# Second attention: where the second batch's normalisation stands among the first block's steps

### What is the reference?

```python
x = x + _L1_attn_ref(_layernorm(x, axis=-1), L1_attn_Wq, L1_attn_Wk, L1_attn_Wv, L1_attn_Wo)

def _L1_attn_ref(hidden_states, Wq, Wk, Wv, Wo):
    NH, NKV, D = (8, 4, 128)
    b, t, _ = hidden_states.shape          # 2, 1024
    q = (hidden_states @ Wq).reshape(b, t, NH, D).transpose(0, 2, 1, 3)
    k = (hidden_states @ Wk).reshape(b, t, NKV, D).transpose(0, 2, 1, 3)
    v = (hidden_states @ Wv).reshape(b, t, NKV, D).transpose(0, 2, 1, 3)
    ...
    q = q * cos + _rotate_half(q) * sin
    k = k * cos + _rotate_half(k) * sin
    ...
    attn = jnp.einsum('bhtd,bhsd->bhts', q, k) * scale
    attn = jnp.where(causal, -jnp.inf, attn)
    attn = jax.nn.softmax(attn, axis=-1)
    out = jnp.einsum('bhts,bhsd->bhtd', attn, v)
    return out.transpose(0, 2, 1, 3).reshape(b, t, NH * D) @ Wo
```

### Which lines change?

The second batch's inverse roots and offsets leave VectorE's prologue and stand at step (0, 0), block 0 and step 0; the first four scaled rows leave ScalarE's prologue for step (0, 1), the next four for (0, 3); the two transposes with their copies move from steps 1 to 4 of block 0 to steps 4 to 7. The projections of batch 1 that stood in block 0 move to block 1, which gets two more places for them, and keys and queries alternate with values (`MIXED_ORDER`) in the first pass. In the prologue VectorE's and ScalarE's work for the fifth rotation (index 4) comes earlier. GpSimd does the rotation with index 3 and then waits for the offsets before the last two. TensorE waits for the last swap ahead of the first use, not ahead of the third turn.

```diff
--- before.py
+++ after.py
@@ -1520,8 +1520,10 @@
 TURN_VALUE, MERGE = NPROJ, NPROJ + 1
 FIRST_ROTATED = [0, 1, 3, 5, 2, 4]
 UNIT_ORDER = FIRST_ROTATED + list(range(NROT, NPROJ))
+MIXED_ORDER = [u for pair in zip(FIRST_ROTATED, range(NROT, NPROJ)) for u in pair] + FIRST_ROTATED[NVAL:]
 USE_LAG = 2
-READY = {(0, 1): ("turn", NCH // B), (0, 2): ("lower", NCH // B), (0, 3): ("turn", NCH // B + 1), (0, 4): ("lower", NCH // B + 1)}
+READY = {(0, 0): ("inverse", NCH // B), (0, 1): ("rows", NCH // B), (0, 3): ("rows", NCH // B + 1),
+         (0, 4): ("turn", NCH // B), (0, 5): ("lower", NCH // B), (0, 6): ("turn", NCH // B + 1), (0, 7): ("lower", NCH // B + 1)}
 MIX = {(4, 4): ("stats", 0), (4, 5): ("stats", 1), (4, 6): ("moments", 0), (4, 7): ("root", 0), (5, 0): ("root", 1), (5, 1): ("root", 2),
        (5, 2): ("rows", 0), (5, 4): ("turn", 0), (5, 5): ("lower", 0), (5, 6): ("turn", 1), (5, 7): ("lower", 1),
        (6, 0): ("gate", 0), (6, 1): ("gate", 1), (6, 2): ("top", 0), (6, 3): ("mark", 0), (7, 0): ("ask", 0),
@@ -1554,7 +1556,7 @@
         ahead = [QB * (k + 1) + c for c in range(QB)] if k + 1 < NB or not last else []
         scores_at = [0, 0, 2, 2] if width == QB else [0, 2, 4, 6]
         if k == 0:
-            units = [(1, u) for u in UNIT_ORDER]
+            units = [(1, u) for u in (MIXED_ORDER if first else UNIT_ORDER)]
         if k == NB // 2:
             units = [] if last else [(0, u) for u in [TURN_VALUE, MERGE] + UNIT_ORDER]
         placed = None
@@ -1572,7 +1574,7 @@
                 yield "close", k - 1
             if first and (k, j) in READY:
                 yield "ready", READY[k, j]
-            if units and j % 2 and not (first and k == 0 and j <= 4):
+            if units and (j % 2 or first and k == 1 and j in (2, 6)) and not (first and k == 0):
                 placed = units.pop(0)
                 yield "project", placed
             if last and (k, j) in MIX:
@@ -1838,7 +1840,9 @@
             pool.wait_ge(first_high, 2)
             pool.tensor_tensor(part_of(1, 0, FIRST_ROTATED[1]), rooms(1)[2], part_of(0, 0, FIRST_ROTATED[1]).bitcast(F32),
                                ALU.subtract).then_inc(second_low, 1)
-            for i in range(URGENT, NROT):
+            add_rotation(0, FIRST_ROTATED[URGENT], URGENT % 2, URGENT + 1)
+            pool.wait_ge(offset_found, 1)
+            for i in range(URGENT + 1, NROT):
                 add_rotation(0, FIRST_ROTATED[i], i % 2, i + 1)
 
             def split_gate():
@@ -1934,11 +1938,9 @@
             a1.take_stats(dve, chain, t.x, TB + 4, 2 * TB)
             take_lowest(1)
             a1.aggregate(dve, chain, TB + 4, 2 * TB)
+            straighten_next(4)
             take_lowest(2)
-            straighten_next(4)
             take_lowest(3)
-            a1.find_inverse(dve, chain, 1)
-            a1.find_offset(dve, 1).then_inc(offset_found, 1)
             straighten_next(5)
 
             def mix(step, i):
@@ -1986,6 +1988,9 @@
 
             def body(g, last):
                 for what, n in attention_order(g == 0, last):
+                    if what == "ready" and n[0] == "inverse":
+                        a1.find_inverse(dve, chain, 1)
+                        a1.find_offset(dve, 1).then_inc(offset_found, 1)
                     if what == "ready" and n[0] == "lower":
                         dve.wait_ge(tr_out, n[1] - FIRST + 1)
                         a1.lower_in(dve, proj_bank[:, :], n[1]).then_inc(tr_low, 1)
@@ -2064,18 +2069,18 @@
             take_value(2)
             exponentiate_first(1)
             take_value(3)
+            swap_next(4)
             exponentiate_first(2)
             exponentiate_first(3)
-            swap_next(4)
-            act.wait_ge(offset_found, 1)
-            scale_rows(FIRST)
             swap_next(5)
 
             def body(g, last):
                 for what, n in attention_order(g == 0, last):
+                    if what == "ready" and n[0] == "rows":
+                        if n[1] == FIRST:
+                            act.wait_ge(offset_found, 1)
+                        scale_rows(n[1])
                     if what == "ready" and n[0] == "turn":
-                        if n[1] == FIRST:
-                            scale_rows(FIRST + 1)
                         act.wait_ge(tr_ready, n[1] - FIRST + 1)
                         a1.raise_in(act, proj_bank[:, :], n[1]).then_inc(tr_out, 1)
                     if what == "mix" and n[0] == "turn":
@@ -2208,8 +2213,6 @@
                             pe.wait_ge(swapped_ready, from_one(4))
                         if g == 0 and m == 1:
                             pe.wait_ge(v_taken, from_one(3))
-                        if g == 0 and m == USE_LAG:
-                            pe.wait_ge(swapped_ready, from_one(NROT))
                         pe.wait_ge(taken[m % 2], from_one(g * (NTURN // 2) + m // 2))
                         for i in range(count):
                             of = slice((first + i) * P, (first + i + 1) * P)
@@ -2221,6 +2224,8 @@
                         b, q, half = BLOCKS[k]
                         if last and m in (NTURN - 2, NTURN - 1):
                             m1.first_up(pe, m - (NTURN - 2))
+                        if g == 0 and m == 0:
+                            pe.wait_ge(swapped_ready, from_one(NROT))
                         if j == 0:
                             pe.wait_ge(out_taken, from_one(g * NB + k))
                         c, first, count = step_of(k, j)
```

### What did one profiled run look like?

The page is one execution under the profiler, slowest core; times in us unless marked ns, Lnnn a source line. Parts: engine busy times, 40 slices in busy tenths (PEclk is TensorE's granted clock), DMA queues, the critical chain, the costliest instruction groups (busy, mean ns, idle before and its releaser), DMA issues.

```text
span 961.3 us, 17522 instructions
## 1 busy us (share of the span) xinstructions
PE 895.2 (93%) x6208; PEld 582.2 (61%) x6208; DVE 725.9 (76%) x1499; ACT 619.7 (64%) x1251; POOL 360.8 (38%) x401
## 2 busy tenths in 40 slices
PE   2689999999999999998799999999999999999998
PEld 1313222322232223455688989988988899889897
DVE  7789999999999998758655555555465556797877
ACT  3258888888888888644755556465555555365765
POOL 5700000000000010121676769386929694147422
PEclk9779999999999999999799999999999999999999
DMA  2410111111000000000000000000000003000000
GB/s 69 136 56 24 34 54 40 39 35 34 23 18 24 20 1 11 8 1 18 1 1 1 1 17 2 2 1 17 1 1 2 1 1 89 1 1 12 12 12 12
DMA packets 23375, 20.10 MB, mean 21 GB/s; under 512 B 5177, under 2 KB 17441, under 8 KB 23289
## 3 DMA queue, kind: packets, MB, share of 16 engines
q1 hardware_dynamic: 23288, 18.99, 6.7%
HBM read 14.26 MB, written 4.59 MB: 20 GB/s over the span
## 4 chain that ended last, share of the span: by engine, by line
PE 63%; DVE 21%; POOL 7%; issue 4%; ACT 2%; DMA 2%; SPq 0%; DVEq 0%; POOLq 0%; ACTq 0%
DVE halves L831 14%; PE a_sum L2231 9%; PE summed L1045 7%; PE m_down L2487 6%; PE score_bank L1032 5%; PE a_turn L2216 4%; PE max_bank L992 4%; PE max_bank L1005 3%; PE a_scores L1734 3%; PE a_scores L1735 3%; PE a_scores L1736 3%; POOL a_rotated L1828 2%; POOL a_crossed L1826 2%; PE m_hid L2305 2%; PE m_hid L2307 2%
## 5 line engine op out<-in xcount | busy, mean ns | idle before, releaser
L956 ACT ACTIVATE probs<-score_bank 128x512 f32<-128x512 f32 x512 | 267.5, 601 | 74.5 <-PE score_bank L1032 74.3
L831 DVE TENSOR_REDUCE halves<-max_bank 128x2 f32<-128x1024 f32 x256 | 298.5, 1219 | 11.6 <-PE max_bank L992 9.5
L2231 PE MATMUL a_sum<-a_v,a_turned 128*128 128x128 f32 x1152 | 165.4, 281 | 2.4 <-ACT a_turned L2091 1.5
L1761 ACT ACTIVATE a_probs<-a_scores,a_lowest 128x896 f32<-128x896 f32 (+7 forms) x128 | 94.9, 742 | 106.9 <-DVE a_lowest L1756 106.0
L2231 PEld LDWEIGHTS a_sum<-a_v,a_turned 128*128 128x128 f32 x1152 | 145.7, 193 | 3.5 <-ACT a_turned L2091 2.1
L992 PE MATMUL max_bank<-k_stack,q_stack 48*128 48x512 bf16 x512 | 117.9, 398 | 25.2 <-DVE halves L831 24.4
L1045 PE MATMUL summed<-probs,v_tile 128*32 128x512 f32 x1024 | 138.1, 612 | 0.0
L1032 PE MATMUL score_bank<-q_stack,k_stack 50*128 50x512 bf16 x512 | 132.4, 385 | 3.2 <-ACT probs L956 2.2
L1756 DVE TENSOR_REDUCE a_lowest<-a_scores 128x1 f32<-128x896 f32 (+7 forms) x128 | 96.3, 755 | 31.4 <-PE a_scores L1738 30.4
L754 POOL COPY v_tile<-values 128x128 f32<-128x128 f32 x16 | 4.7, 295 | 303.6 <-PE summed L1045 303.4
L992 PEld LDWEIGHTS max_bank<-k_stack,q_stack 48*128 48x128 bf16 x512 | 25.2, 93 | 124.7 <-DVE halves L831 110.5
(11 more groups left out here) (343 smaller groups left out, 1622.9 us busy)
## 6 DMA issues: line engine op xcount, KB each, us to landing
rope<-in_rope SPq DMA_DIRECT2D x8, 256.0 KB, 3.0
rope<-in_L_ffn_mlp_w SPq DMA_DIRECT2D x8, 256.0 KB, 4.8
q_parts<-l_q_parts SPq DMA_DIRECT2D x2, 768.0 KB, 4.8
k_parts<-l_k_parts SPq DMA_DIRECT2D x2, 768.0 KB, 6.4
q_stack<-q_parts SPq DMA_DIRECT2D x30, 48.0 KB
k_stack<-k_parts SPq DMA_DIRECT2D x30, 48.0 KB
x<-in_L_attn_x SPq DMA_DIRECT2D x2, 512.0 KB, 4.2
q_stack<-shift SPq DMA_DIRECT2D x64, 2.0 KB
```

What stands on the lines that cost most here:

```text
L831: dve.reduce_max(halves[:, u % 2, half, :].rearrange("p (x t) -> p x t", x=2)[:, :, qt], max_bank[place % RING][:, :, :], AX_X).then_inc(f ...
L956: act.activation(probs[:, step % PROBS, x, :], score_bank[e % SCORES][:, :], ACT.Exp, scale=SCALE0).then_inc(prob_ready, 1)
L1761: act.activation(probs[:, k % 2, c, 0:row_width(n)], row_of(n), ACT.Exp, bias=lowest[:, n % 8:n % 8 + 1], accum_out=weight[:, k % 4, c:c + ...
L2231: last_use = pe.matmul(sum_bank[:, c * P:(c + 1) * P], turned[:, m % SLOTS, i * P:(i + 1) * P], v[:, b, first + i, q, :], start=(first + i ...
```

### How fast was the old version?

| what | value |
|---|---|
| time, median of 3 | 966.38 us (965.5 to 968.18) |
| the profiled execution's own time | 963.35 us |
| its span | 961.3 us |
| TensorE (PE) busy over the span | 895.2 us, 93% |
| VectorE, ScalarE, GpSimd busy | 76%, 64%, 38% |
| mean granted TensorE clock | 0.976 |
| 464 to 470 us: PE busy, granted clock | 5.35 of 6 us, 0.95 |
| 470 to 476 us: PE busy, granted clock | 2.55 of 6 us, 0.90 |
| 476 to 482 us: PE busy, granted clock | 6.00 of 6 us, 0.81 |
| 482 to 500 us: PE busy in each 6 us | 5.94, 6.00, 6.00, clock 1.00 |
| 500 to 520 us and 520 to 560 us: PE busy | 19.23 and 39.26 us, clock 1.00 |

### What was predicted before the run?

TensorE sets the pace from about 500 us, VectorE and ScalarE limit block 0. Idling 3.9, clock 1 and 0.8 us recovered, less 1.5 to 2 and about 1 us: near 3 us, from 966.4 to 963.4 us, range 961.0 to 966.6.

### What happened to the run time?

New time over old: 0.9956, so close to no change.

| | before | changed |
|---|---|---|
| first timing, median | 966.04 us (965.41 to 968.18, 6 runs) | 960.75 us (958.11 to 962.7, 6 runs) |
| ratio, 95% interval | | 0.9956 (0.994 to 0.9972) |
| second timing, median | 964.73 us (962.52 to 966.8, 15 runs) | 962.06 us (960.36 to 966.33, 10 runs) |
| ratio, 95% interval | | 0.9971 (0.9957 to 0.9986) |
| span of the profiled execution | 961.3 us | 960.7 us |

The kernel became faster, by 5.3 us in the first timing and 2.7 us in the second. The two spans differ by only 0.6 us, because in the changed kernel's trace the second attention began 3.2 us later (TensorE's first score tile at 462.34 us, against 459.18 us). Everything ahead of that point is the same work in both, so traces are compared from that first tile on.

What follows compares the result with a forecast made beforehand.

Steps and rivals of the forecast that it cites:

- VectorE and ScalarE limit block 0, new waits of 1.5 to 2 us, and about 1 us where moved projections land: Block 0: VectorE and ScalarE limit, new waits cost 1.5 to 2 us; projections moved to where TensorE is full, about 1 us.
- The longer gap between rotations removes the 0.8 us wait: A projection's 0.8 us wait for a swap that GpSimd had delayed should go, as placed rotations stand further apart.
- 1 us of clock: Matmuls from 474.5 to 478.9 us, behind the stop: lower clock estimated to cost 1.5 us, 1 us of it recovered.
- a risk of lateness: The third held-back rotation of batch 1 arrives late for its scores, part of the case that loses 3 us.
- The rival named in the prediction: Behind the roots: late VectorE reductions and copies, small TensorE waits, lower clock; 3 us lost, about 969.5 us; slower 0.10.

### Why was the prediction right in its direction and near in its size?

The prediction was 963.4 us, 3 us less than before. The first timing gave 5.3 us less (960.75 against 966.04 us, a ratio of 0.9956, interval 0.994 to 0.9972), just below its range of 961.0 to 966.6 us, the second timing 2.7 us less (962.06 against 964.73 us, ratio 0.9971, interval 0.9957 to 0.9986).

**Main cause.** In the kernel before, TensorE stood idle for 3.33 us (469.58 to 472.91 us) in front of the transposes of the second batch's rows. VectorE worked through the thirteen small dependent operations of the inverse roots until 471.08 us, ScalarE was busy with a swap until 471.05 us and then scaled the rows for 1.65 us. Behind the transposes TensorE stood 0.55 us more, because its third turn waited for ScalarE's last swap, which ended at 473.99 us. ScalarE in the kernel before:

```profile
469.85 1.20 ACT L1724 ACTIVATE a_swapped<-a_proj 64x512 f32<-64x512 f32 x2
471.11 1.65 ACT L327 ACTIVATE normed<-x,a_token_root,a_token_inverse 128x128 f32<-128x128 f32 x4
472.79 1.20 ACT L1724 ACTIVATE a_swapped<-a_sum 64x512 f32<-64x512 f32 x2
```

The change puts turns, scores and values in front of the transposes, and that last wait in front of the first values, where the swap is done. From the fifth score tile to the start of block 1 TensorE's idling fell from 3.94 to 0.85 us, and no half clock followed. With only the two transposes put back early, everything else of the change kept, TensorE waited 5.07 and 2.58 us in front of them, and the kernel took 972.2 us, ratio 1.0078. That shows the place of the transposes as the cause. It doesn't give its size, as these stops are longer than the 3.33 us of before. With only the roots put back in VectorE's prologue and the transposes late, the stage was 1.1 us longer than in the changed kernel, and the time, 963.72 us, ratio 0.9989 (0.9971 to 1.0008), was no longer clear of the kernel before. The moved wait for the last swap was not undone by itself.

**"VectorE and ScalarE limit block 0, new waits of 1.5 to 2 us, and about 1 us where moved projections land."** The place was wrong, the sum nearly right. As work the two moved projections cost nothing, for what block 1 receives block 0 no longer does; the price was in waits. Block 0 had only one new wait, 0.82 us for a copy that stands behind the roots. The rest came later: 1.35 us of idling in block 1, where projections at neighbouring steps share one bank and the second waits for the swap or copy of the first (0.90, 0.20 and 0.24 us), and 0.43 us ahead of the second pass, where GpSimd came late to the next weights. Together with the 0.82 us that is 2.6 us, against 2.5 to 3 us in the sum.

**"The longer gap between rotations removes the 0.8 us wait."** That wait, 0.78 us in block 2, did vanish. What block 1 has in its place is already counted in the 2.6 us, so the term holds.

**"1 us of clock."** After its stop TensorE ran at half clock (0.50 from about 474.8 to 478.2 us) in the kernel before; in the changed kernel the clock is 1.00 there. Compared piece by piece, the score tile behind the stop fell from 1.89 us (474.46 to 476.35) to 1.21 us (472.47 to 473.68) and the eight values from 2.02 to 1.11 us, 1.6 us; by TensorE's busy time in the five stages behind the fifth score tile (84.13 us before, 83.06 us after) it is 1.1 us. The term was slightly too small. With the terms as measured, the stretch from the fifth score tile to the second pass adds up to 3.9 + 0.8 + 1.1 - 2.6 = 3.2 us, and it became 3.16 us shorter. Behind it both kernels take the same, 402.5 and 402.6 us, so the saving reached the end whole, as predicted. The Trainium skill, page "TensorE: Matmul & The Clock Gate", section "What's actually happening", says that the throttle has two states, 1.2 and 2.4 GHz, and that activity releases it. By that rule a filled stop saves twice, and the traces agree: 3.9 us of idling went, and 1.1 us of slower matmuls with it.

**What the prediction didn't have: where a slow spell of the clock falls.** Ahead of the attention's first score TensorE idles for 3.7 us in both kernels. The half clock around its new start lasted 6.8 us in the trace of before and 3.4 us in both traces of the changed kernel. So part of the 3.84 us by which the trace became shorter from the first score to the second pass is not due to the change. Up to the fifth score tile three traces of the changed order of work took 9.34 to 9.37 us with a short spell (3.4 us) and two took 10.71 and 10.73 us with a long one (6.8 us); the kernel before took 10.05 us with a long one. With long spells in both, about 2.5 us are left to the change. The order of before up to that tile took 9.55 us with a short spell, when the fifth rotation's share of the prologue was put back; with short spells in both, some 3.3 us are left, an estimate. The predicted 3 us and the second timing's 2.7 us lie between. Why the first timing gave 5.3 us isn't settled: the two intervals overlap (0.9957 to 0.9972), no executed work differs outside the stretch, and the runs of one kernel scatter by 3 to 9 us. Within one kernel the faster executions have the higher mean clock: the kernel before took 962.3 to 963.5 us where it was 0.981 and 966.5 to 969.4 us where it was 0.974 or less. That such spells carry the difference between the timings is therefore likely, and was not shown.

**What it undervalued: two parts of the change that looked minor.** GpSimd's hold was weighed only as a risk of lateness. Without it the kernel took 967.44 us, ratio 1.0026: the thirteen root operations took 6.76 us, not 2.58, since each of the five that began 0.1 to 0.2 us after a GpSimd operation lasted until that one ended. The Trainium skill, page "SBUF — State Buffer", section "Who interferes with whom", states that VectorE operations with two SBUF inputs, against a GpSimd operation that reads SBUF, or in a two-port mode contend with GpSimd for a shared port pair, that the one that begins first has it for its whole instruction, and that the other blocks. The trace agrees: 1.12 to 1.17 us where 0.17 us was due, and no delay for the one that began 0.02 us ahead. One of those delayed has a single SBUF input; the profile doesn't show in which mode it ran. And the mixed order was credited with 0.8 us. With it alone undone the kernel took 967.74 us, ratio 1.003: six rotations in a row hang on GpSimd's 4.7 us each, and TensorE waited 5.5 us in block 1. Either part missing makes the whole change a loss, small but clear of 1 by the intervals (1.0009 to 1.0043 and 1.0011 to 1.005). The rival named in the prediction, VectorE's late copies and several small waits, came true at 0.82 us, not at the 3 us and more that would have turned the sign.

### What carries over to other kernels?

When an engine that sets the pace stands behind a chain of small dependent operations, move the consumer of that chain later in its own order, and see that the operation on which the filling work depends (here VectorE's copy of a turn) stands in front of the chain. Then look at who else runs beside the chain: thirteen operations of 0.17 us are fragile, and a neighbour whose operations take 1.3 us made the chain 2.6 times as long. Work that is displaced must land where the slowest of its helpers has room; here every second place had to go to work that GpSimd does not touch. In a trace whose early part varies by microseconds, compare from the last common event on, stage by stage, and ask what the clock did in each. What a slow spell costs differs with the order of the work (some 0.5 us before, an estimate, and 1.35 us after the change), so it takes traces of each kernel to subtract it.

### What did the runs show of the hardware that was not expected?

- A VectorE operation on 8 numbers per partition took 1.12 to 1.17 us, not 0.17, when a GpSimd tensor operation on 512 had begun 0.1 to 0.2 us before it, and ended with it (four times); behind a GpSimd cast of 0.64 us it took 0.46 us. This held for operations with one SBUF tensor input (the one at 477.80 us) and with two.
- The same 3.7 us of idling went with a slow clock of 3.4 us in four of the eight traces and of 6.8 us in the other four. In the trace of before the clock had fallen while TensorE still stood (457.8 us), in the changed kernel's only 1.3 us after it had begun again (463.6 us).
- Outside such spells the stages of the changed kernel repeated to 0.04 us between its two traces.
